# A pre-norm attention block in float32: the softmax weights carried as narrow rows and widened by 0/1 matmuls instead of by wide copies and transposes

## The chip, the cores and the metric

The kernel runs on one core of one Trainium2 chip. The metric is the device time of one execution in microseconds (us), the median of several runs; lower is better. The core's engines are TensorE (PE in the profile, with PEld for its weight loads), VectorE (DVE), ScalarE (ACT), GpSimd (POOL) and SyncE (SP, which only issues DMAs here).

## The reference, cut to what matters

The input x is 16 batches of 1024 tokens of 256 channels. The block is a layer norm, an attention, a residual, a layer norm, a linear layer with a pooled side path, and a residual. The attention, for one batch, with 16 heads of 16 channels:

```python
w = (x @ W_qkv.T)                                  # 1024 tokens x 256 channels
norm = sqrt(sum(w * w, over tokens))               # per channel
logits = sum((w / max(norm, 1e-12)) ** 2, over the 16 channels of a head) * temp
Pi = softmax(logits, over the 16 heads)            # 1024 tokens x 16 heads
Pi_n = Pi / (sum(Pi, over tokens) + 1e-8)
dots = sum(Pi_n * w * w, over tokens)              # per channel
out = -(w * Pi) / (1 + dots)                       # Pi spread to a head's 16 channels
y = out @ W_out.T + b_out
```

So each batch needs the softmax weights Pi three times: spread from 16 heads to 256 channels (for `dots`, and for `out`), and summed over the tokens.

## The kernel before, in words

Every engine has a program written out by hand, and semaphores tie the programs together. Work is pipelined over the batches: in step `i` TensorE projects batch `i` (`project_w`), ends the attention of batch `i-1` and runs the linear layer of batch `i-2` (`ffn`). Steps 2 to 13 are a loop of four steps per turn, the others are written out ahead of it and behind it. Each engine works strictly in its written order.

The channels lie in two halves (`c` = 0, 1) of 128 partitions, the tokens along the free dimension. Products are made in float32 accuracy by three float32r matmuls (high x high, low x high, high x low). Tokens and channels are turned round by TensorE transposes (`transpose`, L887).

The order on TensorE in a steady step (`step`, L1045) is: four `project_w(i, g)` with a `stage_half` of x1 between the second and the third; `spread_pi(i-1, 1)`; `ffn(i-2, 0)`, `ffn(i-2, 1)`, `stage_xn(i+1, 0)`, `logit_strips(i)`, `ffn(i-2, 2)`, `logit_tokens(i)`, `ffn(i-2, 3)`; `stage_xn(i+1, 1)`; `project_y(i-1, 0..3)`; `spread_pi(i, 0)`; `stage_half` of x1. The last step's tail (from L1081) is `project_y(14, 0)`, `project_y(14, 1)`, `spread_pi(15, 0)`, `project_y(14, 2)`, and so on.

The softmax of batch `i` goes so. `logit_strips` (L966) puts the logits of 16 heads x 1024 tokens into PSUM as four strips of 32 partitions, ACT copies them to SBUF (`save_rows`, L470), `logit_tokens` (L977) transposes them into the second half of the same PSUM bank with tokens on the partitions. VectorE takes the maximum, subtracts it, ACT exponentiates (`exponents`, L475), VectorE sums, inverts, multiplies (`softmax_scale`, L656) and sums the weights over eight tiles (`softmax_tiles`, L661, into `pi_tiles`). ACT then copies the weights 16 times wider, once per half of the channels (`widen_pi`, L449, into `pi_wide`, 128 x 1024 each). TensorE transposes the eight 128 x 128 tiles of `pi_wide` into the PSUM tensor `spread` (`spread_pi`, L984); for `c` = 0 it first sums `pi_tiles` over the partitions with a matmul against `ones` (L989).

VectorE uses `spread` twice per half: `attention_sums` (L669, `dots`) and `attention_u` (L695, `u_ch`); between them lie three hops on one column (`attention_hop`, L682). In `attention_sums` for `c` = 0 it also picks each channel's own head total out of the 16 with `head_mask` (L678, into `pi_tot`).

What sets the order around the change: on VectorE `softmax(i)` is followed by `residuals` (L753), which holds for `k` = 0 to 3 `residual(i-1, k)` (it waits for `project_y(i-1, k)`), after one of them `staged_lo` for the second half of batch `i+1` (`xt_lo`; TensorE waits for it ahead of its next `stage_half`), and four `second_stats`; then comes the next step's `attention_sums`. On ACT, `save_z`, `staged_hi` for that half (`xt_hi`), the two `widen_pi`, four instructions of `normalise(i+2, .., 0)` and the next step's `staged_hi` of x1 (`x1t_hi`) follow each other.

Of the kernel before, what the change touches and what calls it, by code (L numbers as in the profile page):

```python
# [31 lines left out]
F32 = mybir.dt.float32  # L32
F32R = mybir.dt.float32r
# [10 lines left out]
def preln_block(nc, x, w_qkv, temp, w_out, b_out, ffn_weight, disha, out):  # L44
# [22 lines left out]
    with ExitStack() as ctx:  # L67
# [15 lines left out]
        pi_sum = logit[:, 0:H]  # L83
        pi_tot = logit[:, H:H + CH]
# [50 lines left out]
        pi = sb("pi", [P, TILES, H])  # L135
        pi_tiles = sb("pi_tiles", [P, H])
        pi_wide = sb("pi_wide", [P, CH, TILES, P])
        own_pi = sb("own_pi", [P, CH, HC])
# [49 lines left out]
        pi_wide_ready = sem("pi_wide_ready")  # L188
# [215 lines left out]
        def _(act):  # L404
# [92 lines left out]
            widen_pi(0, 0)  # L497
            save_w(1, 1, 1)
            widen_pi(0, 1)
# [10 lines left out]
            widen_pi(1, 0)  # L510
            widen_pi(1, 1)
            normalise(3, 1, 3, 0)

            def step(i, s):
# [36 lines left out]
                if there(i):  # L551
                    widen_pi(i, 0)
                    widen_pi(i, 1)
# [6 lines left out]
        def _(dve):  # L560
# [21 lines left out]
            def fold_weights():  # L582
# [10 lines left out]
                centre_rows(raw_f, f_mean, f_negmean, f_chain, CH, f_centred)  # L593

# [48 lines left out]
            def softmax_shift(b):  # L643
                reach(dve, soft_chain, 4 * b + 1)
# [7 lines left out]
            def softmax_inverse(b):  # L652
                reach(dve, soft_chain, 4 * b + 2)
                nc.vector.reciprocal(exp_inv[:], exp_sum[:]).then_inc(soft_chain, 1)

            def softmax_scale(b):  # L656
                reach(dve, soft_chain, 4 * b + 3)
# [11 lines left out]
            def attention_sums(b, q, c):  # L669
# [5 lines left out]
                if c == 0:  # L675

                    for e in range(CH):
                        nc.vector.scalar_tensor_tensor(out=own_pi[:, e], in0=pi_sum[:, e * HC:(e + 1) * HC], scalar=1.0,  # L678
                                                       in1=head_mask[:], op0=ALU.mult, op1=ALU.mult,
                                                       accum_out=pi_tot[:, e:e + 1]).then_inc(attn_chain, 1)  # L680

            def attention_hop(b, c, n):  # L682
                col = slice(c, c + 1)
                reach(dve, attn_chain, 10 * b + (3, 7)[c] + n)
                if n == 0:
                    ins = nc.vector.scalar_tensor_tensor(out=attn_den[:, col], in0=pi_tot[:, col], scalar=PI_EPS,
# [8 lines left out]
            def attention_u(b, q, c):  # L695
                reach(dve, attn_chain, 10 * b + (6, 10)[c])
# [45 lines left out]
            def softmax(i, s):  # L742
# [8 lines left out]
                softmax_tiles(i)  # L751
# [24 lines left out]
            staged_lo(xt_hi_ready, 2, half(xt_lo, 1), half(xt_hi, 1), xt_lo_ready)  # L776
            dve.wait_ge(xt_staged, 1)
# [15 lines left out]
            staged_lo(xt_hi_ready, 4, half(xt_lo, 1), half(xt_hi, 1), xt_lo_ready)  # L793
# [331 lines left out]
```

## Time and profile before

| | |
|---|---|
| median of 3 runs | 422.0 us (419.8 to 422.41) |
| the profiled execution, its own time | 419.92 us |
| its span, first to last instruction | 418.2 us |
| TensorE busy | 390.1 us, 93% |
| VectorE busy | 343.2 us, 82% |
| ScalarE busy | 305.3 us, 73% |
| GpSimd busy | 305.7 us, 73% |
| granted TensorE clock, mean | 0.999 |

The profiled execution takes 1.7 us more than its span. In a timeline row the first number is the start, the second the length, then engine, line, operation, output and inputs with their shapes, and "x8" for eight merged instructions; square brackets give the idle time of the engine just before, and what ended it. L12 is line 12 of the kernel. A chain row has start, length, engine, output, line and count.

### The profile page before, as it was taken

What the parts mean: (1) busy time and instruction counts of PE and PEld (TensorE: products, weight loads), DVE (VectorE), ACT (ScalarE), POOL (GpSimd) and SP (SyncE); (2) the same over time, 40 slices, a digit from 0 to 9 for tenths busy, and PEclk for the clock granted to TensorE, in tenths of its full rate; (3) what the DMA queues carried; (4) which work ended last, traced back from release to release, by engine and by line L of the source; (5) the groups of instructions that cost most, each with busy time, mean ns of one, the idle gap of its engine ahead of it and who ended that gap; (6) DMA issues with size and microseconds to landing.
All of it is one profiled execution on the core that took longest, in us unless ns stands there. A gap on an engine that the chain in (4) does not pass through costs nothing.

```text
span 418.2 us, 9066 instructions
## 1 busy us (share of the span) xinstructions
PE 390.1 (93%) x3022; PEld 356.3 (85%) x3022; DVE 343.2 (82%) x878; ACT 305.3 (73%) x600; POOL 305.7 (73%) x314
## 2 busy tenths in 40 slices
PE   0787799999999999999999999999999999999886
PEld 0565689989898999989998998989898998988785
DVE  3679998988888898888888898888889886886865
ACT  1488698696887868696987869697887869575430
POOL 3307599789697878879697878969787878864542
PEclk9999999999999999999999999999999999999999
DMA  7600020503205050401305050310405020202022
GB/s 247 227 23 2 0 102 2 201 2 115 89 2 202 2 201 0 169 31 75 125 0 201 0 201 0 129 72 33 168 0 201 0 103 2 100 2 100 2 103 100
DMA packets 6230, 34.82 MB, mean 83 GB/s; under 512 B 896, under 2 KB 1856, under 8 KB 2368
## 3 DMA queue, kind: packets, MB, share of 16 engines
q1 hardware_dynamic: 5312, 33.69, 21.6%
q10 hardware_dynamic: 896, 0.85, 0.7%
q8 instruction: 12, 0.20, 0.2%
q14 instruction: 10, 0.08, 0.1%
HBM read 17.76 MB, written 16.78 MB: 83 GB/s over the span
## 4 chain that ended last, share of the span: by engine, by line
PE 88%; DVE 7%; ACT 2%; DMA 1%; issue 1%; DVEq 0%; ACTq 0%; SPq 0%
PE acc L936 43%; PE acc L925 20%; PE stage L887 13%; PE spread L887 7%; PE logit L973 4%; DMA x_tok<-in_L_attn_x_dram 1%; DVE ln_stats L612 1%; DVE u_ch L699 1%; DVE w_sq L672 1%; PE logit L887 1%; DVE u_lo L705 1%; DVE x1t_lo L564 1%; DVE xt_lo L564 1%; ACT u_hi L435 0%; PE logit L989 0%
## 5 line engine op out<-in xcount | busy, mean ns | idle before, releaser
L323 POOL TENSOR_TENSOR x<-x,z_scaled 128x512 f32<-128x512 f32 x60 | 77.9, 1313 | 15.7 <-ACT z_scaled L445 15.6
L310 POOL TENSOR_TENSOR u_lo<-u_ch,u_hi 128x1024 fp32r<-128x1024 f32 x29 | 69.7, 2404 | 15.0 <-ACT u_hi L435 14.4
L315 POOL TENSOR_TENSOR x_tok<-x_tok,bias 128x2048 f32<-128x2048 f32 x16 | 73.8, 4614 | 0.0
L417 ACT ACTIVATE x1t_hi<-stage 128x1024 fp32r<-128x1024 f32 x31 | 31.9, 1028 | 43.5 <-PE stage L887 43.5
L466 ACT ACTIVATE xn<-x_tok,ln_rstd 128x256 f32<-128x256 f32 x124 | 53.0, 508 | 5.8 <-POOL ln_rstd L341 5.8
L936 PE MATMUL acc<-wo_hi,u_hi 128*128 128x256 f32 x256 | 53.0, 289 | 3.3 <-DVE u_lo L705 2.3
L936 PE MATMUL acc<-wf_hi,x1t_hi 128*128 128x256 f32 x256 | 55.4, 298 | 0.1
L672 DVE SCALAR_TENSOR_TENSOR w_sq<-w_sq,spread 128x1024 f32<-128x1024 f32 x32 | 39.0, 1220 | 19.8 <-PE spread L887 19.8
L341 POOL TENSOR_TENSOR ln_rstd<-ln_var,neg_half 128x8 f32<-128x8 f32 (+1 forms) x33 | 53.1, 1610 | 2.6
L328 POOL TENSOR_TENSOR ln_m<-ln_stats 128x8 f32<-128x8 f32 (+1 forms) x33 | 6.9, 209 | 63.7 <-DVE ln_stats L738 36.4
L729 DVE TENSOR_TENSOR x<-x_tok,acc 128x512 f32<-128x512 f32 x64 | 42.2, 677 | 11.5 <-PE acc L936 11.5
L936 PE MATMUL acc<-wf_hi,x1t_lo 128*128 128x256 f32 x256 | 51.5, 283 | 0.0
L936 PE MATMUL acc<-wo_hi,u_lo 128*128 128x256 f32 x256 | 51.5, 283 | 0.0
L936 PE MATMUL acc<-wo_lo,u_hi 128*128 128x256 f32 x256 | 51.5, 283 | 0.0
L936 PE MATMUL acc<-wf_lo,x1t_hi 128*128 128x256 f32 x256 | 51.5, 283 | 0.0
L445 ACT ACTIVATE z_scaled<-acc,ln_rstd 128x256 f32<-128x256 f32 x120 | 48.6, 481 | 3.1 <-POOL ln_rstd L341 1.9
L612 DVE BATCH_NORM_STATS2 ln_stats<-x_tok 128x6 f32<-128x256 f32 x128 | 44.8, 412 | 6.6 <-DMA x_tok<-in_L_attn_x_dram 6.6
L738 DVE BATCH_NORM_STATS2 ln_stats<-x 128x6 f32<-128x256 f32 x128 | 49.2, 416 | 0.7
L564 DVE TENSOR_TENSOR xt_lo<-stage,xt_hi 128x1024 fp32r<-128x1024 f32 x32 | 39.1, 1220 | 10.5 <-ACT xt_hi L417 10.5
L427 ACT ACTIVATE w_sq<-acc 128x512 f32<-128x512 f32 x64 | 38.3, 598 | 12.0 <-PE acc L925 11.8
L925 PE MATMUL acc<-xt_hi,wq_hi 128*128 128x512 f32 x128 | 43.5, 421 | 1.5 <-ACT xt_hi L417 1.5
L936 PEld LDWEIGHTS acc<-wf_hi,x1t_hi 128*128 128x128 f32 x256 | 39.3, 191 | 6.3 <-issue 5.8
(93 smaller groups left out, 947.2 us busy)
## 6 DMA issues: line engine op xcount, KB each, us to landing
x_tok<-in_L_attn_x_dram SPq DMA_DIRECT2D x15, 1024.0 KB, 5.4
out_dram<-x SPq DMA_DIRECT2D x15, 1024.0 KB, 4.2
x_tok<-in_L_attn_x_dram SPq DMA_DIRECT2D x2, 512.0 KB, 6.4
out_dram<-x SPq DMA_DIRECT2D x2, 512.0 KB, 2.6
raw_q<-in_L_attn_W_qkv_dram ACTq DMA_DIRECT2D x1, 256.0 KB, 6.0
raw_f<-in_L_ffn_weight_dram ACTq DMA_DIRECT2D x1, 256.0 KB, 7.5
raw_o<-in_L_attn_W_out_dram ACTq DMA_DIRECT2D x1, 256.0 KB, 7.8
bias<-in_L_attn_b_out_dram SPq DMA_DIRECT2D x1, 128.0 KB
```

Of the source, the lines that this page charges most:

```text
L310: nc.gpsimd.tensor_tensor(u_lo[:, c], u_ch[:, c], u_hi[:, c].bitcast(F32), ALU.subtract).then_inc(u_lo_ready, 1)
L315: nc.gpsimd.tensor_tensor(x_tok[:, slot], x_tok[:, slot], bias[:].unsqueeze(1).to_broadcast([P, TILES, D]), ALU.add).then_inc(biased, 1)
L323: nc.gpsimd.tensor_tensor(x1[:, q, pair], x1[:, q, pair], z_scaled[:, pair], ALU.add).then_inc(out_ready, 1)
L341: nc.gpsimd.tensor_tensor(ln["rstd"][:, q, ts], ln["var"][:, q, ts], neg_half[:, ts], ALU.pow).then_inc(rstd_ready, 1)
L445: ins = nc.scalar.activation(z_scaled[:, t], acc[:, (1 + k) % 3, j * D:(j + 1) * D], ACT.Copy, scale=ln2["rstd"][:, q, t:t + 1])
L466: ins = nc.scalar.activation(xn[:, t], x_tok[:, slot, t], ACT.Copy, scale=ln1["rstd"][:, q, t:t + 1])
L564: nc.vector.tensor_tensor(dst, src, hi.bitcast(F32), ALU.subtract).then_inc(done, 1)
L612: ins = nc.vector.bn_stats(ln1_stats[:, slot % 2, t], x_tok[:, slot, t])
L738: ins = nc.vector.bn_stats(ln2_stats[:, q, t], x1[:, q, t])
L887: return nc.tensor.transpose(dst, src, ident[0:n, 0:n])
L925: ins = nc.tensor.matmul(acc[:, g % 3], w[:, d, chan], xt[:, d, cols], start=(n == 0 and d == 0), stop=(n == 2 and d == CH - 1))
L936: ins = nc.tensor.matmul(acc[:, bank, j * D:(j + 1) * D], a[:, c, tok], w[:, c], start=(n == 0 and c == 0), stop=(n == 2 and c == CH - 1))
```

## The change

The softmax weights are no longer copied wide. `softmax_scale` writes them in place in PSUM (`expd`). ACT copies them to SBUF rounded to float32r (`pi_high`), VectorE takes the rest (`softmax_low`), so that `pi_pair` holds high and low part of 16 heads for 8 tiles of tokens: 256 columns. TensorE turns these round with two transposes (`pi_to_rows`): 128 partitions are 4 strips x (high, low) x 16 heads, 256 columns are tokens. ACT copies that to SBUF as `pi_rows` with the row sums beside it (`save_pi_rows`, `accum_out`), and `own_rowsums` sets the row sums into one of two columns. `spread_pi` is now four float32r matmuls of 256 columns per half, whose weights (`widen`, 0 or 1) pick the strip, add high and low part and repeat each head 16 times. `head_totals` is one float32 matmul of two columns that gives each channel's own head total directly. The constants `widen`, `widen_any` and `own_half` are made once on VectorE (`widen_weights`). So that a strip holds a run of tokens, `logit_strips` now reads 256 neighbouring columns.

Where the new pieces stand: on TensorE `pi_to_rows(i)` stands between `project_y(i-1, 1)` and `project_y(i-1, 2)` (batch 0: just ahead of `spread_pi(0, 0)`; batch 1: ahead of `project_y(0, 3)`; batch 15: after `project_y(14, 1)`, just ahead of `spread_pi(15, 0)`), `head_totals(i)` after `spread_pi(i, 0)`. On ACT `pi_high`, `save_pi_rows` and `own_rowsums` stand where the two `widen_pi` stood (batch 0: `save_w(1, 1, 1)` between the first two). On VectorE `softmax_low` stands after `residual(i-1, 0)` (batch 0: after `staged_lo`; batch 15: right after the softmax), and `softmax_tiles` and the two own-head sums go. The bookkeeping of the semaphores is left out below.

```diff
@@ ScalarE
-            def widen_pi(b, c):
-
-                reach(act, spread_done, CH * (b - 1) + c + 1)
+            def pi_high(b):
+
+                reach(act, pi_rows_done, b)
                 reach(act, pi_ready, b + 1)
-                heads = pi[:, :, c * HC:(c + 1) * HC]
-                nc.scalar.activation(pi_wide[:, c].rearrange("p t (h e) -> p t h e", e=DH),
-                                     heads.unsqueeze(3).to_broadcast([P, TILES, HC, DH]),
-                                     ACT.Copy).then_inc(pi_wide_ready, 1)
+                nc.scalar.activation(pi_pair[:, :, 0], expd, ACT.Copy).then_inc(pi_hi_ready, 1)
+
+            def save_pi_rows(b):
+
+                reach(act, spread_done, CH * b)
+                reach(act, tot_done, b)
+                reach(act, pi_rows_done, b + 1)
+                nc.scalar.activation(pi_rows[:], logit_rows, ACT.Copy,
+                                     accum_out=pi_rowsum[:]).then_inc(pi_rows_ready, 1)
+
+            def own_rowsums(b):
+
+                reach(act, pi_rows_ready, b + 1)
+                nc.scalar.activation(own_rows[:], own_half[:], ACT.Copy,
+                                     scale=pi_rowsum[:]).then_inc(own_rows_ready, 1)
...
                 if there(i):
-                    widen_pi(i, 0)
-                    widen_pi(i, 1)
+                    pi_high(i)
+                    save_pi_rows(i)
+                    own_rowsums(i)
@@ VectorE
+            def widen_weights():
+
+                dve.wait_ge(consts_ready, 1)
+                nc.vector.tensor_reduce(head_sel[:], ident[:].rearrange("p (g h) -> p h g", h=H), AX.X,
+                                        ALU.add).then_inc(f_chain, 1)
+                nc.vector.tensor_reduce(strip_sel[:], ident[:].rearrange("p (j w) -> p j w", w=STRIP), AX.X,
+                                        ALU.add).then_inc(f_chain, 1)
+                dve.wait_ge(f_chain, CH + 3)
+                nc.vector.tensor_copy(widen_all[:].rearrange("p c (h e) -> p c h e", e=DH),
+                                      head_sel[:].rearrange("p (c h) -> p c h", c=CH).unsqueeze(3)
+                                      .to_broadcast([P, CH, HC, DH])).then_inc(widen_ready, 1)
+                dve.wait_ge(f_chain, CH + 4)
+                dve.wait_ge(widen_ready, 1)
+                for j in range(STRIPS):
+                    nc.vector.tensor_scalar(widen[:, j], widen_all[:], strip_sel[:, j:j + 1], None,
+                                            ALU.mult).then_inc(widen_ready, 1)
+                nc.vector.tensor_tensor(widen_any[:], widen_all[:, 0], widen_all[:, 1],
+                                        ALU.add).then_inc(widen_ready, 1)
+                nc.vector.tensor_reduce(own_half[:], head_sel[:].rearrange("p (c h) -> p c h", c=CH), AX.X,
+                                        ALU.add).then_inc(widen_ready, 1)
...
-                nc.vector.tensor_tensor(pi[:], expd, exp_inv[:].unsqueeze(2).to_broadcast([P, TILES, H]),
-                                        ALU.mult).then_inc(soft_chain, 1)
-
-            def softmax_tiles(b):
-
-                reach(dve, soft_chain, 4 * b + 4)
-                nc.vector.tensor_reduce(pi_tiles[:], pi[:].rearrange("p t h -> p h t"), AX.X,
-                                        ALU.add).then_inc(pi_ready, 1)
+                nc.vector.tensor_tensor(expd, expd, exp_inv[:].unsqueeze(2).to_broadcast([P, TILES, H]),
+                                        ALU.mult).then_inc(pi_ready, 1)
+
+            def softmax_low(b):
+
+                reach(dve, pi_hi_ready, b + 1)
+                nc.vector.tensor_tensor(pi_pair[:, :, 1], expd, pi_pair[:, :, 0].bitcast(F32),
+                                        ALU.subtract).then_inc(pi_lo_ready, 1)
...
-                if c == 0:
-
-                    for e in range(CH):
-                        nc.vector.scalar_tensor_tensor(out=own_pi[:, e], in0=pi_sum[:, e * HC:(e + 1) * HC], scalar=1.0,
-                                                       in1=head_mask[:], op0=ALU.mult, op1=ALU.mult,
-                                                       accum_out=pi_tot[:, e:e + 1]).then_inc(attn_chain, 1)
...
                 for k in range(PAIRS):
                     residual(i - 1, (s - 1) % RING, k)
+                    if k == 0:
+                        softmax_low(i)
                     if k == staged_at:
...
             staged_lo(xt_hi_ready, 2, half(xt_lo, 1), half(xt_hi, 1), xt_lo_ready)
+            widen_weights()
             dve.wait_ge(xt_staged, 1)
...
             staged_lo(xt_hi_ready, 4, half(xt_lo, 1), half(xt_hi, 1), xt_lo_ready)
+            softmax_low(0)
@@ TensorE
-                    quarters = w_sq[:, q, c].rearrange("p (k j n) -> p j k n", j=STRIPS, n=P)
                     for j in range(STRIPS):
-                        ins = nc.tensor.matmul(logit_rows[j * STRIP:(j + 1) * STRIP], coef[:, c], quarters[:, j],
+                        ins = nc.tensor.matmul(logit_rows[j * STRIP:(j + 1) * STRIP], coef[:, c],
+                                               w_sq[:, q, c, j * QT * P:(j + 1) * QT * P],
...
+            def pi_to_rows(b):
+
+                reach(pe, pi_lo_ready, b + 1)
+                for k in range(QT):
+                    ins = transpose(logit[:, k * P:(k + 1) * P],
+                                    pi_pair[:, k * STRIPS:(k + 1) * STRIPS].bitcast(F32).rearrange("p j l h -> p (j l h)"))
+                ins.then_inc(pi_rows_done, 1)
+
             def spread_pi(b, c):
 
                 reach(pe, u_ready, CH * b + c)
                 if c == 0:
-                    reach(pe, pi_ready, b + 1)
-                    nc.tensor.matmul(pi_sum, ones[:], pi_tiles[:], start=True, stop=True)
-                reach(pe, pi_wide_ready, CH * b + c + 1)
-                for t in range(TILES):
-                    ins = transpose(spread[:, t * P:(t + 1) * P], pi_wide[:, c, t])
+                    reach(pe, pi_rows_ready, b + 1)
+                for j in range(STRIPS):
+                    ins = nc.tensor.matmul(spread[:, j * QT * P:(j + 1) * QT * P], widen[:, j, c], pi_rows[:],
+                                           start=True, stop=True)
                 ins.then_inc(spread_done, 1)
+
+            def head_totals(b):
+
+                reach(pe, own_rows_ready, b + 1)
+                nc.tensor.matmul(pi_tot, widen_any[:], own_rows[:], start=True, stop=True).then_inc(tot_done, 1)
...
             project_y(0, 2)
+            pi_to_rows(1)
             project_y(0, 3)
             spread_pi(1, 0)
+            head_totals(1)
...
                 for k in range(PAIRS):
+                    if k == PAIRS // 2:
+                        pi_to_rows(i)
                     project_y(i - 1, k)
                 spread_pi(i, 0)
+                head_totals(i)
...
             project_y(b - 1, 1)
+            pi_to_rows(b)
             spread_pi(b, 0)
+            head_totals(b)
```

## Rows read from the trace of the kernel before

**Rows 1.** The page: busy time and the chain that ended last.
```profile
PE 390.1 (93%) x3022; PEld 356.3 (85%) x3022; DVE 343.2 (82%) x878; ACT 305.3 (73%) x600; POOL 305.7 (73%) x314
...
PE 88%; DVE 7%; ACT 2%; DMA 1%; issue 1%; DVEq 0%; ACTq 0%; SPq 0%
```

**Rows 2.** The chain in order of time, one steady step (124 to 151 us).
```profile
125.22 0.13 PE logit L989 x2
125.35 0.92 PE spread L887 x8
...
127.14 2.74 PE acc L925 x12
...
133.49 0.87 PE spread L887 x8
...
140.75 0.22 PE logit L887 x2
...
143.27 5.75 PE acc L936 x48
149.01 0.13 PE logit L989 x2
```

**Rows 3.** Windows: length, busy PE, PEld, DVE, ACT, POOL, granted clock, DMA.
```profile
80.00:376.00 296.00, 296.00 (x2334) 272.59 (x2333) 251.87 (x654) 236.19 (x470) 240.32 (x231) 1.00 0.22 82
...
29.50:54.80 25.30, 18.85 (x143) 16.09 (x143) 23.37 (x61) 18.96 (x37) 15.62 (x15) 1.00 0.01 2
```

**Rows 4.** Timeline of all engines in the same step.
```profile
143.50 0.29 DVE L658 TENSOR_TENSOR pi<-logit,exp_inv 128x128 f32<-128x128 f32 x1
143.55 1.03 ACT L417 ACTIVATE xt_hi<-stage 128x1024 fp32r<-128x1024 f32 x1
...
144.46 2.01 ACT L454 ACTIVATE pi_wide<-pi 128x1024 f32<-128x1024 f32 x2
...
144.80 0.69 DVE L729 TENSOR_TENSOR x<-x_tok,acc 128x512 f32<-128x512 f32 x1 [0.59 <-PE acc L936]
```

**Rows 5.** Groups by line and shape, whole span: busy us, mean ns of one.
```profile
L427 ACT ACTIVATION_READ_ACCUMULATOR w_sq<-acc 128x1 f32 x64 | 12.7, 198 | 0.0
...
L473 ACT ACTIVATE logit_sb<-logit 128x256 f32<-128x256 f32 x16 | 6.1, 382 | 3.6 <-PE logit L973 3.5
...
L664 DVE TENSOR_REDUCE pi_tiles<-pi 128x16 f32<-128x128 f32 x16 | 6.1, 379 | 0.5
...
L678 DVE SCALAR_TENSOR_TENSOR own_pi<-logit,head_mask 128x8 f32<-128x8 f32 x32 | 4.7, 183 | 0.0
...
L477 ACT ACTIVATE logit<-shifted 128x128 f32<-128x128 f32 x16 | 4.5, 282 | 9.4 <-DVE shifted L645 9.4
```

**Rows 6.** The chain in order of time, the tail (376 us on).
```profile
383.82 0.93 PE spread L887 x8
...
391.43 0.14 issue
```

**Rows 7.** Timeline of TensorE in the step of rows 2: project_y 2 begins.
```profile
145.97 0.40 PE L936 MATMUL acc<-wo_hi,u_hi 128*128 128x256 f32 x2
```

**Rows 8.** Timeline of all engines where the next step begins.
```profile
150.10 1.22 DVE L672 SCALAR_TENSOR_TENSOR w_sq<-w_sq,spread 128x1024 f32<-128x1024 f32 x1 [0.26 <-PE spread L887]
...
150.97 1.03 ACT L417 ACTIVATE x1t_hi<-stage 128x1024 fp32r<-128x1024 f32 x1 [2.35 <-PE stage L887]
```

**Rows 9.** Timeline of VectorE in the lead-in (14 to 82 us).
```profile
22.98 1.13 DVE L780 TENSOR_SCALAR xn<-x_tok,ln_rstd 128x256 f32<-128x256 f32 x4
...
26.08 0.16 DVE L624 TENSOR_REDUCE norm_pair<-half_sq 128x2 f32<-128x4 f32 x1 [1.70 <-ACT w_sq L427]
...
50.30 0.68 DVE L729 TENSOR_TENSOR x<-x_tok,acc 128x512 f32<-128x512 f32 x1
...
55.25 1.21 DVE L672 SCALAR_TENSOR_TENSOR w_sq<-w_sq,spread 128x1024 f32<-128x1024 f32 x1
```

**Rows 10.** Timeline of ScalarE in the lead-in.
```profile
50.95 1.02 ACT L417 ACTIVATE xt_hi<-stage 128x1024 fp32r<-128x1024 f32 x1 [1.86 <-PE stage L887]
```

More of the change, by code:

```diff
@@ L82, in preln_block @@
         spread_halves = spread[:].rearrange("p (c n) -> p c n", c=CH)
-        pi_sum = logit[:, 0:H]
-        pi_tot = logit[:, H:H + CH]
+        pi_tot = logit[:, QT * P:QT * P + CH]
         ones = sb("ones", [P, P])
@@ L134, in preln_block @@
         exp_inv = sb("exp_inv", [P, TILES])
[L135 to L138, printed above, removed]
+        pi_pair = sb("pi_pair", [P, TILES, 2, H], F32R)
+        pi_rows = sb("pi_rows", [P, QT * P], F32R)
+        pi_rowsum = sb("pi_rowsum", [P, 1])
+        own_rows = sb("own_rows", [P, CH])
+        own_half = sb("own_half", [P, CH])
+        widen_any = sb("widen_any", [P, P])
+        head_sel = sb("head_sel", [P, H])
+        strip_sel = sb("strip_sel", [P, STRIPS])
+        widen_all = sb("widen_all", [P, CH, P])
+        widen = sb("widen", [P, STRIPS, CH, P], F32R)
         dots = sb("dots", [P, CH])
@@ L187, in preln_block @@
         pi_ready = sem("pi_ready")
-        pi_wide_ready = sem("pi_wide_ready")
+        pi_hi_ready = sem("pi_hi_ready")
+        pi_lo_ready = sem("pi_lo_ready")
+        pi_rows_done = sem("pi_rows_done")
+        pi_rows_ready = sem("pi_rows_ready")
+        widen_ready = sem("widen_ready")
+        own_rows_ready = sem("own_rows_ready")
+        tot_done = sem("tot_done")
         spread_done = sem("spread_done")
@@ L496, in _ @@
             staged_hi(xt_staged, 4, half(xt_hi, 1), xt_hi_ready)
-            widen_pi(0, 0)
+            pi_high(0)
             save_w(1, 1, 1)
-            widen_pi(0, 1)
+            save_pi_rows(0)
+            own_rowsums(0)
             save_w(1, 1, 2)
@@ L509, in _ @@
             staged_hi(xt_staged, 6, half(xt_hi, 1), xt_hi_ready)
-            widen_pi(1, 0)
-            widen_pi(1, 1)
+            pi_high(1)
+            save_pi_rows(1)
+            own_rowsums(1)
             normalise(3, 1, 3, 0)
@@ L643, in softmax_shift @@
             def softmax_shift(b):
-                reach(dve, soft_chain, 4 * b + 1)
+                reach(dve, soft_chain, 3 * b + 1)
                 nc.vector.tensor_tensor(shifted[:], logits, top[:].unsqueeze(2).to_broadcast([P, TILES, H]),
@@ L652, in softmax_inverse @@
             def softmax_inverse(b):
[L653 removed]
+                reach(dve, soft_chain, 3 * b + 2)
                 nc.vector.reciprocal(exp_inv[:], exp_sum[:]).then_inc(soft_chain, 1)
             def softmax_scale(b):
[L657 to L665 removed]
+                reach(dve, soft_chain, 3 * b + 3)
+                nc.vector.tensor_tensor(expd, expd, exp_inv[:].unsqueeze(2).to_broadcast([P, TILES, H]),
[4 more added lines that the diff above has]
+                                        ALU.subtract).then_inc(pi_lo_ready, 1)
             def attention_sums(b, q, c):
@@ L674, in attention_sums @@
                                                accum_out=dots[:, col]).then_inc(attn_chain, 1)
-                if c == 0:
-                    for e in range(CH):
-                        nc.vector.scalar_tensor_tensor(out=own_pi[:, e], in0=pi_sum[:, e * HC:(e + 1) * HC], scalar=1.0,
-                                                       in1=head_mask[:], op0=ALU.mult, op1=ALU.mult,
-                                                       accum_out=pi_tot[:, e:e + 1]).then_inc(attn_chain, 1)
             def attention_hop(b, c, n):
                 col = slice(c, c + 1)
-                reach(dve, attn_chain, 10 * b + (3, 7)[c] + n)
+                reach(dve, attn_chain, 8 * b + 4 * c + 1 + n)
                 if n == 0:
+                    reach(dve, tot_done, b + 1)
                     ins = nc.vector.scalar_tensor_tensor(out=attn_den[:, col], in0=pi_tot[:, col], scalar=PI_EPS,
@@ L695, in attention_u @@
             def attention_u(b, q, c):
-                reach(dve, attn_chain, 10 * b + (6, 10)[c])
+                reach(dve, attn_chain, 8 * b + 4 * c + 4)
                 reach(dve, u_lo_ready, CH * (b - 1) + c + 1)
@@ L843, in step @@
                     residuals(i, s, 0)
+                else:
+                    softmax_low(i)
             run_steps(dve, step, LOOP[0], B)
@@ L1026, in _ @@
             pe.wait_ge(wt_lo, 3)
+            pe.wait_ge(widen_ready, 3 + STRIPS)
+            pi_to_rows(0)
             spread_pi(0, 0)
+            head_totals(0)
             project_w(1, 2)
```

3 lines of the change are left out of this document (1 added, 2 removed).

## The prediction

> **What bounds the kernel now.** I read the page first: TensorE is busy for 93% of the span and carries 88% of the chain that ended last, the other engines are busy for 73 to 82% [rows 1]. Then the chain in order of time: in a steady step it holds nothing but TensorE pieces, from one sum against `ones` at 125.22 to the next at 149.01, so a step costs 23.79 us [rows 2]. The busy times by window say the same of the whole middle: from 80 to 376 us TensorE is busy for 296.00 of 296.00 us at full granted clock, VectorE for 252, ACT for 236 [rows 3]. The reader is to see that there only TensorE's own work counts. Between 29.5 and 54.8 us it is the other way round: TensorE is busy for 18.85 of 25.30 us, VectorE for 23.37 [rows 3]; the chain there, as behind 376 us, changes between engines, and I went through the timelines of single engines. So three sums are needed: the steady steps by TensorE's work, the lead-in and the tail by waits.
>
> **Steady step: what TensorE loses and gains.** Eight transposes of `pi_wide` cost 0.87 us for `c` = 1 and 0.92 us for `c` = 0, right after the sum against `ones` [rows 2]. In their place stand four float32r matmuls of 256 columns with 128 x 128 weights. That shape is in the trace: 48 of `project_y` in 5.75 us, 0.120 us each with their weight loads [rows 2]. Four make 0.48 us. A half so saves 0.39 us (0.44 for `c` = 0 if the extra 0.05 us, which follow the float32 sum, go away; they may just move to the transposes behind `head_totals`, so I take 0.39). Bounds: at 0.109 us each, as a transpose (0.87/8), a half saves 0.43; at 0.228, as a 512-column matmul (2.74/12 [rows 2]), it costs 0.04 more than before. I take 0.120, the row of the same shape and type.
>
> `pi_to_rows` adds two float32 transposes between float32r matmuls. `logit_tokens` is the same thing in such a place: 0.22 us [rows 2]; bounds 0.22 and 0.26, with the 0.05 again. `head_totals` (float32, two columns) replaces the sum against `ones` (16 columns, 0.13 us [rows 2]): nothing, bounds 0 and 0.13 less. The strips of logits read neighbouring columns instead of two pieces, as many as before: nothing, with 0.05 either way.
>
> One rule that speaks against this stands by itself. The rows give 0.109 us for a transpose of 128 columns and 0.228 us for a 512-column matmul [rows 2]. The Trainium skill (TensorE: Matmul & The Clock Gate, section Back-to-back issue gap) states for a stream of weight loads and matmuls about 81 ns at 128 columns and about 131 ns at 512, so an estimate of some 98 ns at 256; by it a half would save 0.26 us and the whole gain would be smaller by 2 to 3 us. The trace shows neither figure, so the sum keeps the rows.
>
> Sum of a step: -0.39 - 0.39 + 0.22 = -0.56 us. Steps 2 to 14 have all three, 13 x 0.56 = 7.3; step 15 has only `c` = 1, 0.39. Together -7.7 us, if no new wait appears.
>
> **Does a new wait appear in a steady step?** The new chain goes VectorE, ACT, VectorE, TensorE, ACT, TensorE. In the times of the step shown: the scaling ends at 143.79, ACT is through with `xt_hi` near 144.5 [rows 4], so `pi_high` (128 x 128, 0.28 us as the exponential [rows 5]) ends near 144.75. `residual` 0 runs from 144.80 to 145.49 [rows 4]; `softmax_low` (0.29 us, as the scaling [rows 4]) starts behind it with the usual small overlap and ends near 145.71. From VectorE's end to a transpose's start the trace shows 0.14 us [rows 6], so 145.85. TensorE comes there when `project_y` 2 began before, at 145.97 [rows 7]. Spare: 0.12 us, little, but on the right side. `pi_high` itself has 0.7 us to spare against `residual` 0.
>
> The transposes then end near 146.4; `save_pi_rows` costs 0.38 + 0.20 (copy of 128 x 256 and accumulator read [rows 5]), `own_rowsums` some 0.2: done at 147.2. TensorE needs them at 149.0, two products later. Spare: 1.8 us. On ACT `normalise` (1.7 us) and `x1t_hi` stand behind this wait; ACT sat idle for 2.35 us ahead of `x1t_hi` [rows 8], and it trades 2.01 us of wide copies [rows 4] for some 1.06. Hidden.
>
> VectorE loses `pi_tiles` (0.38) and two own-head sums (0.18 each [rows 5], 0.3 with overlap and reads) and gains `softmax_low`. `pi_tiles` lay within the wait of 0.59 us for `project_y` 0 [rows 4]; `softmax_low` doesn't, so what follows it on VectorE (`xt_lo`, three residuals) is 0.29 us later, and `attention_sums` begins near 150.3 instead of 150.10 [rows 8], now by VectorE and no longer by `spread`. Next due is `x1t_lo`, whose input ACT gives only near 151.8; the own-head sums between them are gone. Hidden, and -0.56 us stands.
>
> **Lead-in.** `widen_weights` is new on VectorE at 23 us: two reductions of 128 x 128 (0.30 + 0.29), a 128 x 256 copy (0.35), four multiplications of 128 x 256 at the pace of that operation in L780 (1.13/4 = 0.28 [rows 9]), an addition (0.25), a small reduction (0.16): about 2.5 us. VectorE waits 1.70 us for ACT right afterwards [rows 9], so 0.8 come out. From there VectorE works on almost without a wait, so batch 0's scaling ends at 34.5 instead of 33.8. `softmax_low(0)` stands behind `xt_lo` and ends near 36.1, the transposes near 36.5, `save_pi_rows` near 37.1, `spread_pi(0, 0)` near 37.7, and `attention_sums` starts 1.2 us later than before. The own-head sums give 0.3 of that back, and the last `save_w` of batch 1, which now comes later than the step that needs it, takes it again: 1.2 us at `project_y(0, 0)`.
>
> Then `softmax_low` must stall once. For batch 1 `pi_high` stands behind the `xt_hi` that began at 50.95 [rows 10] because it waits for transposes after `project_y(0, 1)`; it can end near 52.2, in the old times, while `residual` 0 ended at 50.98 [rows 9]. VectorE stands still for 1.2 to 1.5 us with `xt_lo`, the residuals and `attention_sums` (55.25, no wait ahead of it [rows 9]) queued behind. TensorE waits first for `xt_lo`, then for `x1t_lo`: about 1.0 us more. Lead-in +2.2 us; bounds 0 (all hidden) and +3.9 (2.5 and 1.4 with nothing hidden).
>
> **Tail.** For batch 15 `pi_to_rows` and `spread_pi` stand side by side, so ACT's copy is exposed: some 0.22 + 0.25 + 0.6 us ahead of a `spread` that then takes 0.45 less than its 0.93 [rows 6]. `attention_sums` starts 0.4 us later; the own-head sums behind it (0.3) are gone. I take +0.2; bounds -0.3 and +0.9.
>
> **Sum.** -7.7 + 2.2 + 0.2 = -5.3 us. The profiled execution took 419.9 us, which gives 414.6. It lies at the low end of the runs shown (419.8 to 422.41, median 422.0); from the median the same sum gives 416.7. I predict the middle, 415.6.
>
> **Rivals.** (a) The lead-in costs nothing, because its stalls replace waits of TensorE that are there already: -7.5 us, 412.4 from the one and 414.5 from the other. For it: TensorE idles for a quarter of that stretch. Against: VectorE, on which the new work falls, does not [rows 3].
>
> (b) The spare 0.12 us at `pi_to_rows` isn't there, as each price ahead of it is borrowed from a neighbour, and TensorE waits 0.2 to 0.35 us a step: 13 of these take 2.6 to 4.5 us, time 418 to 420, no change that can be told.
>
> (c) Slower: the stall of batch 1 happens in every step. Place: `softmax_low` in VectorE's queue ahead of `xt_lo` and three residuals. Price: if `pi_high` ends later than `residual` 0 by s, TensorE loses about s - 0.1 a step. At s = 0.5 the gain is gone (13 x 0.4 = 5.2), from s = 0.85 it is slower by over 1%; at the 1.4 us of batch 1 the time is 415.6 + 13 x 1.3 = 432.5. For it: the same order of code does it in batch 1. Against: in a steady step `stage_xn(i+1, 1)` stands ahead of `project_y` 0, and ACT is through with `xt_hi` 0.9 us before `residual` 0 ends [rows 4].
>
> (d) The change doesn't do what it says, since the new matmuls don't follow each other at 0.120 us: at 0.228 the 27 halves cost 1.1 us more than before instead of 10.5 less, time 427.
>
> **How the numbers follow.** The forecast gets 0.45, (a) 0.17, (b) 0.24, (c) 0.10, (d) 0.04. The forecast's own range comes from lead-in and tail, 412.5 to 418. The range given takes in (a) and (b): 411 to 420. About 1% (4.2 us) is what a measurement of this kernel can tell from no change. Faster by over 1%: (a) and most of the forecast (0.40), 0.57. Slower: (d) and (c) but for its part below s = 0.85, 0.12. Within 1%: 0.31.
>
> **What would show it.** Four `spread` matmuls in 0.48 us and two new transposes in 0.22; a step of 23.2 us; no wait of TensorE between 60 and 375 us; `softmax_low` ending some 0.25 us before TensorE's `project_y` 2 used to begin; one stall of VectorE near 52 us of 1.2 to 1.5 us; step 2's work on TensorE some 2 us later than before. The prediction is wrong if steady steps show a wait of TensorE ahead of `pi_to_rows` or of x1's transposes, or if the lead-in moves by less than 1 or more than 3.5 us.

## The result, and the profile after

The changed kernel takes 416.19 us (median of 6 runs, 413.92 to 417.51), the kernel before 420.36 us in 6 runs beside it: ratio 0.9885, 95% interval 0.9862 to 0.9907, so 3.9 to 5.8 us less. The profiled execution took 413.92 us with a span of 412.2 us, 6.0 us below the span of the one before.

The page of after, busy times and the shares of the chain that ended last (of before: [rows 1]):

```profile
PE 382.2 (93%) x2926; PEld 348.0 (84%) x2926; DVE 337.4 (82%) x823; ACT 289.0 (70%) x632; POOL 305.9 (74%) x314
...
PE 85%; DVE 8%; ACT 3%; issue 2%; DMA 1%; DVEq 0%; ACTq 0%; SPq 0%
```

TensorE lost 7.9 us of work, more than the span lost. The chain in order of time, one steady step of after (of before: [rows 2]):

```profile
126.00 0.12 PE logit L1051 x2
126.12 0.93 PE stage L933 x8
...
133.43 0.47 PE spread L1044 x4
...
145.67 0.22 PE logit L933 x2
...
148.76 0.46 PE spread L1044 x4
149.22 0.12 PE logit L1051 x2
```

A step is 149.22 - 126.00 = 23.22 us, 0.57 less than before. The reader is to see the four matmuls in 0.46 and 0.47 us where eight transposes stood, the two new transposes in 0.22 us at 145.67, and the extra 0.05 us: the x1 transposes behind `head_totals` take 0.93 us now. It had stood in `spread`, and has moved.

The timeline of all engines around the new hop (of before: [rows 4, 7, 8]):

```profile
144.01 0.28 ACT L464 ACTIVATE pi_pair<-logit 128x128 fp32r<-128x128 f32 x1
...
144.26 0.69 DVE L770 TENSOR_TENSOR x<-x_tok,acc 128x512 f32<-128x512 f32 x1 [0.92 <-PE acc L982]
...
144.87 0.28 DVE L710 TENSOR_TENSOR pi_pair<-logit,pi_pair 128x128 fp32r<-128x128 f32 x1
...
145.50 0.38 PE L933 MATMUL logit<-ident,pi_pair 128*128 128x128 f32 x2
...
146.00 0.38 ACT L471 ACTIVATE pi_rows<-logit 128x256 fp32r<-128x256 f32 x1 [1.71 <-PE logit L933]
...
146.51 0.30 ACT L477 ACTIVATE own_rows<-own_half,pi_rowsum 128x2 f32<-128x2 f32 x1
```

`softmax_low` ends at 145.15, the transposes start at 145.50 with no wait in their row. With 0.14 us from VectorE's end to a transpose's start [rows 6], 0.21 us are spare. The waits of TensorE between 60 and 372 us (what waits, for what, total, times, longest) are a single line:

```profile
PE stage L933 <- DVE x1t_lo L589: 0.2, 1, 0.2
```

That wait still belongs to the lead-in, as it ends at 59.92 us; from 61 to 372 us TensorE waits for nothing.

The lead-in on VectorE (of before: [rows 9]):

```profile
23.52 1.15 DVE L634 TENSOR_SCALAR widen<-widen_all,strip_sel 128x256 fp32r<-128x256 f32 x4
...
26.30 0.16 DVE L670 TENSOR_REDUCE norm_pair<-half_sq 128x2 f32<-128x4 f32 x1
...
53.08 0.29 DVE L710 TENSOR_TENSOR pi_pair<-logit,pi_pair 128x128 fp32r<-128x128 f32 x1 [1.60 <-ACT pi_pair L464]
...
57.51 1.21 DVE L718 SCALAR_TENSOR_TENSOR w_sq<-w_sq,spread 128x1024 f32<-128x1024 f32 x1
```

`widen_weights` took 2.2 us and filled the wait of 1.70 us, and `norm_pair` comes 0.2 us later (26.30 for 26.08). But the two executions did not begin alike. VectorE's first operation, which waits for the first load, stands so in before and in after:

```profile
6.60 1.41 DVE L612 BATCH_NORM_STATS2 ln_stats<-x_tok 128x6 f32<-128x256 f32 x4 [6.60 <-DMA x_tok<-in_L_attn_x_dram]
6.28 1.40 DVE L658 BATCH_NORM_STATS2 ln_stats<-x_tok 128x6 f32<-128x256 f32 x4 [6.28 <-DMA x_tok<-in_L_attn_x_dram]
```

The load landed 0.32 us earlier in after, by no doing of the change, and what follows it started as much earlier. Counted from the load, `norm_pair` is 0.54 us late. Further on VectorE stands still for 1.60 us at batch 1's `softmax_low`, and `attention_sums` comes 2.3 us later (57.51 for 55.25). What reached TensorE is read from its timeline, the first `project_y` of batch 0 and the second `spread` of batch 1. Before:

```profile
46.94 0.48 PE L936 MATMUL acc<-wo_hi,u_hi 128*128 128x256 f32 x2 [1.55 <-DVE u_lo L705]
...
61.92 1.04 PE L887 MATMUL spread<-ident,pi_wide 128*128 128x128 f32 x8
```

After:

```profile
47.84 0.47 PE L982 MATMUL acc<-wo_hi,u_hi 128*128 128x256 f32 x2 [1.55 <-DVE u_lo L746]
...
63.61 0.63 PE L1044 MATMUL spread<-pi_rows,widen 128*128 128x256 f32 x4
...
378.30 0.71 PE L1044 MATMUL spread<-pi_rows,widen 128*128 128x256 f32 x4 [0.74 <-ACT pi_rows L471]
```

TensorE is 0.9 us late at `project_y(0, 0)` and 1.7 us at the second `spread` of batch 1; counted from the load, 1.2 and 2.0 us. The last row is the tail's new wait for ACT's copy. Taking these points apart, the span changed by -0.3 (the earlier load), +2.0 (lead-in), -8.05 (from there to the linear layer's third piece of step 15) and +0.35 (tail). So the change itself took 5.7 us off the span.

### The profile page after: what moved, and what is told of

Read it like the earlier page. It is cut to its first block, busy times and chain, and to the rows that moved or that the text cites. A ratio compares the mean times of both kernels' runs of the same rounds, so it can differ in the third digit from the quotient of the medians.

```text
span 412.2 us, 8850 instructions
## 1 busy us (share of the span) xinstructions
PE 382.2 (93%) x2926; PEld 348.0 (84%) x2926; DVE 337.4 (82%) x823; ACT 289.0 (70%) x632; POOL 305.9 (74%) x314
## 4 chain that ended last, share of the span: by engine, by line
PE 85%; DVE 8%; ACT 3%; issue 2%; DMA 1%; DVEq 0%; ACTq 0%; SPq 0%
PE acc L982 43%; PE acc L971 20%; PE stage L933 13%; PE logit L1018 4%; PE spread L1044 3%; PE logit L933 2%; DMA x_tok<-in_L_attn_x_dram 1%; DVE x L770 1%; DVE x1t_lo L589 1%; DVE xt_lo L589 1%; ACT xt_hi L428 1%; DVE ln_stats L658 1%; DVE u_ch L740 1%; DVE u_lo L746 1%; DVE ln_stats L779 1%
## 5 line engine op out<-in xcount | busy, mean ns | idle before, releaser
L982 PE MATMUL acc<-wo_hi,u_hi 128*128 128x256 f32 x256 | 54.2, 293 | 3.2 <-DVE u_lo L746 2.3
L982 PE MATMUL acc<-wf_hi,x1t_hi 128*128 128x256 f32 x256 | 54.3, 293 | 0.1
L589 DVE TENSOR_TENSOR x1t_lo<-stage,x1t_hi 128x1024 fp32r<-128x1024 f32 x31 | 37.9, 1221 | 9.4 <-ACT x1t_hi L428 9.4
```

The source lines that it names most:

```text
L589: nc.vector.tensor_tensor(dst, src, hi.bitcast(F32), ALU.subtract).then_inc(done, 1)
L982: ins = nc.tensor.matmul(acc[:, bank, j * D:(j + 1) * D], a[:, c, tok], w[:, c], start=(n == 0 and c == 0), stop=(n == 2 and c == CH - 1))
```

## The experiments

**Is TensorE's pace the price of everything?** `e1_spread_twice` issues each `spread` matmul twice, with the same outcome:

```diff
                 for j in range(STRIPS):
-                    ins = nc.tensor.matmul(spread[:, ...
+                    for _ in range(2):
+                        ins = nc.tensor.matmul(spread[:, ...
```

> Each of the four float32r matmuls of a half is issued twice (the second writes the same values over the first); nothing else changes. Theory 'TensorE's pace': in steps 2 to 15 every TensorE instruction counts, 27 halves (13 of c = 0, 14 of c = 1) x 4 x 0.12 us = 13.0 us more, with up to 1 us from lead-in and tail: 429 to 430.5 us against 416.2 of the changed kernel, and a step of 24.2 us. Rival 'relief': the gain came from the shorter work on ACT and VectorE, and TensorE has room: 416 to 418 us, step near 23.2 us.

428.88 us, ratio to before 1.0204 (1.0179 to 1.0230). The chain in order of time, one step:

```profile
132.11 0.91 PE spread L1045 x8
133.02 0.12 PE logit L1052 x2
...
140.44 0.94 PE spread L1045 x8
...
156.24 0.91 PE spread L1045 x8
```

Eight cost 0.91 to 0.94 us where four cost 0.46, and a step is 156.24 - 132.11 = 24.13 us. The time grows by 12.7 us in all, 0.1 us less than the lower end of what was expected. The theory holds: what TensorE is given more is paid.

**How near is the wait at the transposes?** `e2_low_late` puts `softmax_low` behind `xt_lo` in the steady steps; `e3_low_late_rows_late` does the same and moves the transposes from ahead of `project_y` 2 to ahead of `project_y` 3.

```diff
@@ VectorE (both)
-                    if k == 0:
+                    if k == 0 and staged_at:
                         softmax_low(i)
...
+                    if k == 0 and not staged_at:
+                        softmax_low(i)
@@ TensorE (e3 only)
-                    if k == PAIRS // 2:
+                    if k == PAIRS - 1:
                         pi_to_rows(i)
```

> In steady steps softmax_low stands behind xt_lo instead of ahead of it on VectorE; batches 0, 1 and 15 as they are. Theory 'small spare': softmax_low comes 1.13 us later, TensorE had 0.12 to 0.25 us to spare at pi_to_rows, so it waits 0.9 to 1.0 us in each of 13 steps: 12 to 13 us more, 428 to 429.5 us, the wait shown at the transposes of pi_pair. Rival 'loose': TensorE's spare there is over 1 us, and the time stays within 415.5 to 418 us.

> As the run before, with pi_to_rows moved from ahead of project_y 2 to ahead of project_y 3 in steady steps. Theory 'small spare': the 1.4 us of one more product cover the delay, save_pi_rows still ends 0.3 us or more before spread_pi, and the time is that of the changed kernel, 415 to 417.5 us, without a wait of TensorE from 65 to 365 us. Rival 'copy exposed': ACT's copy and row sums then stand on TensorE's path, 0.3 to 0.6 us in each of 13 steps, 420 to 424 us.

e2: 428.33 us, ratio 1.0198 (1.0172 to 1.0225). From the waits of TensorE in its profile:

```profile
PE logit L935 <- DVE pi_pair L710: 10.6, 15, 1.4
```

The line is of the whole run; 13 of the 15 waits, 8.9 us, stand in the steady steps. With `xt_lo` ahead of it `softmax_low` starts 1.13 us later behind `residual` 0 (1.74 us after its start for 0.61), 0.21 are spare, and a steady step takes 24.10 us for 23.21, 0.89 more. By the medians it is 0.93 ((428.33 - 416.19) / 13). e3: 415.75 us, ratio 0.9909 (0.9878 to 0.9941), no such wait in the steady steps, as the transposes are due one product later there. So the wait that rival (b) feared is real, at the price that (c) gave, delay less spare. The cause that (c) names, a late `pi_high`, was not tried; in the step shown above `pi_high` ends at 144.29, 0.66 us before `residual` 0 does.

**What do lead-in and tail hold?** `e4_lead_and_tail` moves three calls: `widen_weights` to the start of VectorE's program, `softmax_low(1)` behind the second residual, batch 15's transposes ahead of `project_y(14, 1)`. (`widen_weights` also gets a semaphore of its own, as it now runs ahead of the counts that it used.)

```diff
@@ VectorE
+            widen_weights()
             ...
-            widen_weights()
@@ VectorE, residuals
-                    if k == 0:
+                    if k == staged_at:
                         softmax_low(i)
-                    if k == staged_at:
                         staged_lo(...
@@ TensorE, tail
+            pi_to_rows(b)
             project_y(b - 1, 1)
-            pi_to_rows(b)
```

> Three places outside the steady steps: widen_weights stands ahead of the first statistics (VectorE waits there for the first load), softmax_low of batch 1 stands after residual 1 instead of residual 0, and in the tail pi_to_rows(15) stands ahead of project_y(14, 1). Theory 'lead-in and tail cost what they show': 0.5 + 0.8 + 0.5 us come back, 414 to 415 us against 416.2, span of the profile near 410.5 to 411.0. Rival 'covered': these stalls stand beside other waits, less than 0.4 us comes back, 415.8 to 416.4 us.

413.10 us (412.1 to 414.35), ratio 0.9828 (0.9802 to 0.9854): 3.1 us below the changed kernel by medians, more than its lead-in and tail had lost. Half of its runs had a mean granted clock of 1.0 and took 412.2 us, half 0.988 to 0.991 and 414.2 us. The half at full clock is 1.7 us below the one run of the changed kernel at full clock (413.92 us), for 1.8 us expected. The rest looks like a matter of the clock.

**What the clock takes.** Windows of e3's lead-in (length, busy PE, PEld, DVE, ACT, POOL, granted clock, DMA):

```profile
40.00:44.00 4.00, 1.10 (x9) 0.72 (x12) 3.20 (x14) 3.73 (x9) 1.60 (x1) 1.00 0.01 2
44.00:48.00 4.00, 3.31 (x27) 2.45 (x20) 3.55 (x6) 2.75 (x5) 0.78 (x1) 0.63 0.00 0
48.00:52.00 4.00, 4.00 (x20) 4.00 (x20) 3.06 (x8) 1.48 (x5) 2.33 (x6) 0.51 0.00 0
```

After a stretch in which TensorE was busy for 1.10 of 4 us, the granted clock falls to 0.63 and 0.51, the lower of its two levels (1.2 of 2.4 GHz). The profiles of e1, e2 and e4 show such a fall too, from 36 us on (0.69, 0.63 and 0.57 from 36 to 40 us). The profiled executions of before and after stay at full clock there, after behind nearly the same stretch:

```profile
40.00:44.00 4.00, 1.11 (x10) 0.59 (x9) 3.21 (x14) 3.82 (x9) 1.43 (x1) 1.00 0.01 2
44.00:48.00 4.00, 2.45 (x27) 1.70 (x28) 3.67 (x6) 2.98 (x6) 0.94 (x1) 1.00 0.00 0
```

So the clock falls behind such waits in some executions and not in others; what decides between them is not shown here. Three kernels test whether the waits are what lets it fall: spare matmuls of 512 columns, whose output is overwritten before anything reads it, stand in TensorE's lead-in waits of the kernel before (`e5_filled_before`), of the changed kernel (`e6_filled_after`) and of e4's (`e7_filled_best`).

```diff
+            def fill(n, bank):
+                for _ in range(n):
+                    nc.tensor.matmul(acc[:, bank], wq_hi[:, 0, 0:P], wq_hi[:].rearrange("p c d -> p (c d)"),
+                                     start=True, stop=True)
...
+            fill(5, 2)
```

> The kernel before, with 21 spare matmuls (512 columns, into a PSUM bank that is free) put where TensorE waits in the lead-in, shorter than each wait; nothing is left out. Theory 'clock': the executions differ because TensorE's granted clock falls in the lead-in in some of them; with the waits filled it stays up (0.998 or more in each execution), and the median goes to that of the undisturbed ones, 419.5 us (span 417.8) instead of 420.0. Rival 'other noise': clocks and times scatter as before, 419.4 to 421.6.

> The changed kernel with 28 such spare matmuls in its longer waits. Theory 'clock': the changed kernel loses more to it than the one before, since TensorE waits longer in its lead-in; filled, every execution has 0.998 or more and about the 412.2 us span of the profiled one, median 414.0 us instead of 416.2, so the change is worth 5.5 to 6 us between the two filled kernels. Rival 'other noise': 415.5 to 416.5, with clocks of 0.984 to 0.995 as seen.

> The kernel of the fourth run (lead-in and tail rearranged) with the same spare matmuls. Theory 'clock': 412.1 us in nearly every execution (span 410.4) instead of a median of 413.1. Rival 'other noise': 412.1 to 414.3 scattered as there.

| | without spare matmuls | with | clock with |
|---|---|---|---|
| before | 420.92 (17 runs) | 419.77 (12 runs) | 0.996 to 0.999 |
| changed (e6) | 416.19 | 414.18 | 0.996 to 1.0 |
| rearranged (e4, e7) | 413.10 | 411.81 | 0.999 to 1.0 |

Work that computes nothing makes all three faster. (The 416.19 and 413.10 us were taken at other times than the filled kernels, beside 420.36 and 419.99 us of the kernel before; both numbers of the first line stem from the same time.) The same windows in e6's profile:

```profile
40.00:44.00 4.00, 3.64 (x20) 2.47 (x23) 3.21 (x14) 3.78 (x9) 1.55 (x1) 1.00 0.01 2
44.00:48.00 4.00, 3.60 (x33) 2.54 (x28) 3.67 (x6) 3.02 (x6) 0.84 (x1) 1.00 0.00 0
48.00:52.00 4.00, 4.00 (x36) 4.00 (x35) 2.90 (x8) 1.36 (x5) 2.49 (x6) 1.00 0.02 4
```

With the lead-in's clock out of the comparison the change is worth 419.77 - 414.18 = 5.6 us, both measured at the same time. The tail is not filled, and there the clock can still fall: in e8's profile (e8 follows below) it is 0.57 from 384 to 388 us. e7 is the fastest of all: ratio to before 0.9796 (0.9773 to 0.9818), against 0.9850 (0.9827 to 0.9872) for e6.

**Which part of the lead-in?** From here on all kernels are e6 plus one edit. `e8_widen_early` moves `widen_weights` alone, `e9_low1_later` moves `softmax_low(1)` alone, both as in e4.

> The changed kernel with the spare matmuls, and widen_weights at the start of VectorE's list. Theory (the four copies cost the lead-in little, since VectorE waited there anyway): 0.2 to 0.5 us come back against the 414.18 us of the kernel with the spare matmuls, 413.7 to 414.0. Rival (they are covered altogether): 414.1 to 414.5. The sum of the prediction (0.8 us late at VectorE, and on from there): 413.3 or less.

> The changed kernel with the spare matmuls, and softmax_low(1) behind the residual of batch 1 on VectorE. Theory (VectorE's stall of 1.6 us there is passed on to TensorE): the stall goes, 0.8 to 1.0 us come back against 414.18 us, 413.2 to 413.4. Rival (the stall is covered by what VectorE would wait for later): 414.2.

413.63 and 413.71 us, 0.5 us below e6 each; their ratios, 0.9829 (0.9813 to 0.9844) and 0.9827 (0.9811 to 0.9842), overlap e6's interval, so the medians alone don't settle it. The rows do. For e8, VectorE's timeline from the last operation ahead of the old place of `widen_weights` to `norm_pair`, in e6:

```profile
21.47 1.23 DVE L589 TENSOR_TENSOR xt_lo<-stage,xt_hi 128x1024 fp32r<-128x1024 f32 x1 [0.34 <-ACT xt_hi L428]
...
26.25 0.16 DVE L670 TENSOR_REDUCE norm_pair<-half_sq 128x2 f32<-128x4 f32 x1
```

and in e8:

```profile
20.95 1.23 DVE L590 TENSOR_TENSOR xt_lo<-stage,xt_hi 128x1024 fp32r<-128x1024 f32 x1 [0.40 <-ACT xt_hi L429]
...
25.17 0.16 DVE L671 TENSOR_REDUCE norm_pair<-half_sq 128x2 f32<-128x4 f32 x1 [1.68 <-ACT w_sq L439]
```

That is 4.22 us for 4.78: of the 2.2 us of `widen_weights` the lead-in paid 0.56, a little over the 0.2 to 0.5 expected, and they were not covered altogether. For e9, TensorE's timeline from the first `spread` of batch 1 to the second, in e6:

```profile
55.01 0.62 PE L1052 MATMUL spread<-pi_rows,widen 128*128 128x256 f32 x4
63.49 0.63 PE L1052 MATMUL spread<-pi_rows,widen 128*128 128x256 f32 x4
```

and in e9:

```profile
55.57 0.62 PE L1051 MATMUL spread<-pi_rows,widen 128*128 128x256 f32 x4
63.47 0.63 PE L1051 MATMUL spread<-pi_rows,widen 128*128 128x256 f32 x4
```

7.90 us for 8.48: of VectorE's 1.60 us stall 0.6 come back, less than the 0.8 to 1.0 expected. The rest of e7's gain must be the third edit, in the tail, which was not run alone. By the medians it is 1.35 us. In the chains the way from step 15's `logit_tokens` to VectorE's last addition takes 36.57 us in e6 (371.47 to 408.04) and 35.70 in e7 (370.37 to 406.07), so there it is 0.87.

**Is the relief of the other engines worth anything?** `e10_act_load_back` gives ScalarE a copy of 128x1024 in each step, the load that the change took from it.

```diff
                 nc.scalar.activation(own_rows[:], ...
+                nc.scalar.activation(act_spare[:], widen[:].bitcast(F32).rearrange("p j c n -> p (j c n)"), ACT.Copy)
```

> The changed kernel with the spare matmuls, and one extra 128x1024 copy of a constant on ScalarE in each step, behind own_rowsums: about the load that the change took from ScalarE. Theory (TensorE sets the pace, what ScalarE was relieved of is worth nothing by itself): it hides under the 1.8 us that ScalarE waits ahead of the copy of x1t_hi, 414.2 to 414.6 us. Rival (the relief of ScalarE is the gain): 5 us back, 419 us.

413.92 us, ratio 0.9840 (0.9819 to 0.9861): nothing. ScalarE's timeline shows where it went, into the wait ahead of `x1t_hi`, which fell from 1.82 to 0.94 us:

```profile
146.59 1.05 ACT L480 ACTIVATE act_spare<-widen 128x1024 f32<-128x1024 f32 x1
...
150.18 1.03 ACT L429 ACTIVATE x1t_hi<-stage 128x1024 fp32r<-128x1024 f32 x1 [0.94 <-PE stage L935]
```

`e11_own_sums_back` gives VectorE the two own-head sums back, made of constants.

```diff
+                if c == 0:
+                    for e in range(CH):
+                        nc.vector.scalar_tensor_tensor(out=own_spare[:, e], in0=head_mask[:], scalar=1.0, in1=head_mask[:],
+                                                       op0=ALU.mult, op1=ALU.mult, accum_out=tot_spare[:, e:e + 1])
```

> The changed kernel with the spare matmuls, and the two own-head sums with their accumulator reads back on VectorE in each step, into a tile that nothing reads. Theory (hidden in the steady steps under the 0.7 us that VectorE waits ahead of x1t_lo; 0.3 to 0.6 us lost in the lead-in and the tail): 414.2 to 414.9 us. Rival (the relief of VectorE is the gain, 0.3 us a step): 418 us.

441.77 us, ratio 1.0477 (1.0446 to 1.0508): 27.6 us more than e6, so theory and rival both fell. VectorE's timeline in a steady step:

```profile
135.52 2.02 DVE L725 SCALAR_TENSOR_TENSOR own_spare<-head_mask 128x8 f32<-128x8 f32 x1
...
137.48 0.15 DVE L725 SCALAR_TENSOR_TENSOR own_spare<-head_mask 128x8 f32<-128x8 f32 x1
```

and GpSimd's:

```profile
132.90 4.62 POOL L328 TENSOR_TENSOR x_tok<-x_tok,bias 128x2048 f32<-128x2048 f32 x1
```

An operation of 8 columns takes 2.02 us, and ends (137.54) when GpSimd's addition ends (137.52); in 12 of 16 steps the first of the two takes 1.46 to 2.75 us and ends 0.02 to 0.03 us after such an addition. In the other four it takes 0.16 us, and no addition runs beside it. The sums of the kernel before never did that: 0.183 us in the mean of 32 [rows 5], with one operand in PSUM. Here both lie in SBUF. The Trainium skill (SBUF — State Buffer, section SBUF: two separate sides) says that a VectorE operation with two SBUF inputs and a GpSimd operation that reads SBUF shut each other out of a shared pair of ports for a whole instruction. The trace agrees, to 0.02 us in the step shown. `e12_own_sums_psum` reads one operand from PSUM:

```diff
-                                  ... in0=head_mask[:], scalar=1.0, in1=head_mask[:],
+                                  ... in0=spread[:, 0:HC], scalar=1.0, in1=head_mask[:],
```

> The kernel of the last run, but the two sums read one operand from PSUM (eight columns of spread) and one from SBUF, as the sums of the kernel before did, and not both from SBUF. Theory (it was not the two sums that cost 27.6 us there, but that each first one stood still until GpSimd's addition of 128x2048 had ended, 12 times by up to 2.0 us, and nothing of that kind if one operand is in PSUM): the sums take 0.15 to 0.18 us each in all 16 steps, TensorE waits nowhere between 60 and 372 us, 414.2 to 414.9 us. Rival (two more sums on VectorE are what it can't hide, whatever they read): 430 us or more. Third possibility (the stop of 4.8 us that no row explains, where the loop turns, comes from the longer program of VectorE and stays): two or three stops more, 420 to 428 us.

425.84 us, ratio 1.0099 (1.0070 to 1.0128). All 32 sums take 0.158 to 0.166 us, though in 12 of 16 steps the first again starts while the addition runs, so the operands had been it; but 11.7 us over e6 remain. VectorE's timeline at one of two places, four steps apart, where its loop turns:

```profile
148.39 1.27 DVE L776 TENSOR_TENSOR x<-x_tok,acc 128x512 f32<-128x512 f32 x2
154.38 1.22 DVE L720 SCALAR_TENSOR_TENSOR w_sq<-w_sq,spread 128x1024 f32<-128x1024 f32 x1 [4.72 <-issue]
```

TensorE's timeline behind it:

```profile
156.97 1.09 PE L939 MATMUL stage<-ident,x 128*128 128x128 f32 x8 [3.79 <-DVE x1t_lo L591]
...
158.48 1.05 PE L985 MATMUL acc<-xt_hi,wq_lo 128*128 128x512 f32 x2
```

and the page's line on instruction queue 14:

```profile
q14 instruction: 20, 0.16, 0.1%
```

VectorE stands for 4.72 us with nothing that the profile could name, twice; TensorE waits 3.79 us and then runs at the lower clock for some 4 us (a pair of 512-column matmuls in 1.05 us for 0.62). Queue 14 moved 20 packets of instructions, for 10 in the profiles of before, of the changed kernel and of e10. The third possibility held: two stops, and a time between 420 and 428 us. The profile also tells when the packets came, here within the stop shown (149.66 to 154.38 us) and from 150 to 330 us:

```profile
q14 instruction: 1, 0.01, 0.4%
q14 instruction: 9, 0.07, 0.1%
```

The second stop has one packet too; before, the changed kernel and e10 have none from 150 to 330 us. That the stop is the reloading of VectorE's program for the jump back fits the place and the packets. It also fits what the Trainium skill says (Runtime: NRT & Kernel Launch, section Instruction fetch mechanics: a taken branch to a page that is not held stalls until that page is fetched); the reloading was not tried by itself. Nor is it shown what brings it about: a turn of VectorE's loop counts 325 instructions in this trace and 309 in the changed kernel, but 323 in the kernel before, which has no stop. The two more, or the place of the loop in the program, may decide. The stops are in e11 too (4.76 and 4.63 us). Two sums in themselves cost no wait in the ten other steps of the loop.

## Why the prediction came out as it did

**The steady step** was sized right: 0.46 to 0.47 us for 0.48, 0.22 for 0.22, 23.22 for 23.2, and the 0.05 us did move to the next transposes. Bounds by a transpose's or a 512-column matmul's pace were not needed. The estimate of 98 ns a matmul that the prediction drew from the Trainium skill (TensorE: Matmul & The Clock Gate, section Back-to-back issue gap) isn't borne out: 0.47/4 = 0.117 us with the weight load. The middle of the kernel lost 8.05 us for 7.7.

**The spare at the transposes** was predicted at 0.12 us and is 0.21, on the same side; e2 showed that it decides 12 us. `own_rowsums` took 0.30 us for 0.2, with no effect. What VectorE does behind `softmax_low` is hidden as predicted.

**The lead-in** cost 2.0 us for 2.2, counted from the load; between the two profiles it looks like 1.7, as the load came 0.32 us earlier. `widen_weights` took 2.2 us for 2.5 and made VectorE 0.54 us late for 0.8. `project_y(0, 0)` came 1.2 us late, as predicted; `widen_weights` explains about half of it (e8), and that the rest is the longer way to `spread` was not tried by itself. The one stall of VectorE was foreseen with its place and 1.2 to 1.5 us; it was 1.60 us and made TensorE 0.8 us later for 1.0. The prediction left out that TensorE's own work shrinks there too, by some 0.2 us at its own prices (-0.39 and +0.22), so the waits alone come near 1.0, by estimate. Removed alone (e9), the stall gave back 0.6.

**The tail** cost 0.35 us for 0.2, for the reason given: ACT's copy is exposed by 0.74 us.

**From the profile to the median.** Predicted were -5.3 us. Between the two profiled executions it was -6.0, of which 0.3 is the earlier load; between the two filled kernels -5.6, between the medians -4.2. The prediction took the spread of the runs before as given and didn't ask what made it: the clock after TensorE's waits, in the lead-in above all. Only one of the changed kernel's six runs, the profiled one, kept the clock at 0.999; the others had 0.984 to 0.995 and took at least 2.0 us more. The predicted 415.6 lies beside 416.19 in part by luck: the middle between execution and median was taken, and what the clock costs was not known.

Rival (a) gave too little to the lead-in, (b) was excluded by 0.21 us and the wait line (and its wait made to happen in e2), (c) by the 0.66 us between the end of `pi_high` and that of `residual` 0, (d) by the chain.

## What to carry to other kernels

Where one engine is busy throughout, only what is taken from that engine counts: 0.57 us a step came back in full, and the microsecond taken from ScalarE was worth nothing. A dependent hop through three engines is free as long as the profile shows its spare time at the point where the result is due, so place it by that row, and look separately at the first and the last pass, where the same order of code stalls. Before trusting a difference of 1%, look at the granted clock of lead-in and tail in several runs, and at when the first load landed.

## What the runs showed of the hardware that was not expected

- Waits in the lead-in can be paid twice: after 1.10 of 4 us busy, e3's next 8 us ran at 0.63 and 0.51 of the clock, while after, with 1.11 of 4 us, kept it. Of 44 runs of the kernel before that stood beside the experiments, 13 had a mean clock of 0.996 or more (419.3 to 420.0 us), 31 had 0.989 to 0.992 (420.0 to 421.9 us). With spare matmuls in the lead-in's waits all 12 had 0.996 or more (419.4 to 420.4 us).
- A VectorE operation of 8 columns with both operands in SBUF took up to 2.75 us beside GpSimd's addition, until that had ended; with one operand in PSUM it took 0.16 us beside the same addition.
- A loop on VectorE that grew from 309 to 325 instructions a turn stopped for 4.72 us at each of its two jumps back, with no wait in the program and a packet of instructions starting within each stop; the loop of the kernel before, with 323, did not stop.
